# Unread products on TensorE in the setup and behind the score products of the first block of a language-model tower

**Profile.** How to read it: one execution, slowest core, us unless ns; L and a number is a source line. 1 busy time by engine, 2 the same in 40 slices (tenths; PEclk the granted TensorE clock), 3 DMA queues, 4 the chain that set the end, 5 groups by cost and what they waited for, 6 DMA issues and landing times.

```text
span 939.7 us, 19767 instructions
## 1 busy us (share of the span) xinstructions
PE 898.3 (96%) x5588; PEld 718.8 (76%) x5588; DVE 575.1 (61%) x1896; ACT 511.8 (54%) x1596; POOL 379.9 (40%) x382
## 2 busy tenths in 40 slices
PE   4578999999999999999999999999999999999998
PEld 2456878878787887878788887878787787878766
DVE  3455847557474756758475675847567484756643
ACT  2366656646464664646466464646656454565621
POOL 1233344425344442534444253444435343444412
PEclk9558999999999999999999999999999999999999
DMA  5344012040301204030120403022030402113000
GB/s 178 76 149 112 19 49 63 15 96 13 77 20 49 61 14 95 14 78 17 51 59 14 95 14 87 10 60 48 25 85 14 95 11 58 40 27 83 12 12 23
DMA packets 28773, 49.77 MB, mean 53 GB/s; under 512 B 7521, under 2 KB 14689, under 8 KB 28749
## 3 DMA queue, kind: packets, MB, share of 16 engines
q1 hardware_dynamic: 27660, 48.17, 20.2%
q0 software_dynamic: 1088, 1.31, 0.9%
HBM read 9.60 MB, written 8.39 MB: 19 GB/s over the span
## 4 chain that ended last, share of the span: by engine, by line
PE 92%; DVE 2%; ACT 2%; SPq 1%; issue 1%; DMA 1%; POOL 0%; ACTq 0%; DVEq 0%; POOLq 0%
PE ps_vec L1086 19%; PE ps_acc L1127 19%; PE ps_t L1011 10%; PE ps_acc L1098 9%; PE ps_vec L1052 9%; PE ps_s L1002 7%; PE ps_o L1030 4%; PE ps_vec L940 3%; PE ps_vec L1044 2%; PE ps_o L1066 2%; PE ps_turn L940 2%; PE ps_o L1117 1%; PE ps_turn L1117 1%; PE ps_turn L1030 1%; DMA q_stack<-q_l 1%
## 5 line engine op out<-in xcount | busy, mean ns | idle before, releaser
L372 POOL TENSOR_TENSOR work<-work,row_inv 128x768 f32<-128x768 f32 x128 | 188.5, 1472 | 191.5 <-DVE row_inv L710 191.4
L498 ACT COPY work<-ps_t 128x512 f32<-128x512 f32 x192 | 113.5, 591 | 89.8 <-PE ps_t L1011 88.7
L487 ACT ACTIVATE work<-ps_s,row_min 128x128 f32<-128x128 f32 x256 | 94.3, 368 | 116.6 <-PE ps_t L1011 66.2
L700 DVE CUSTOM_DVE_ANT_0 ps_s<-ps_s,mask 128x128 f32<-128x128 f32 x256 | 74.4, 290 | 109.3 <-PE ps_s L1002 105.7
L1011 PE MATMUL ps_t<-ident,work 128*128 128x128 f32 x768 | 121.0, 281 | 4.6 <-ACT work L498 2.6
L1002 PE MATMUL ps_s<-k_stack,q_stack 96*128 96x128 f32 (+1 forms) x512 | 112.2, 306 | 12.5 <-ACT work L489 7.3
L1002 PEld LDWEIGHTS ps_s<-k_stack,q_stack 96*128 96x128 f32 x512 | 89.6, 196 | 42.8 <-ACT work L489 14.5
L489 ACT ACTIVATE work<-ps_s,row_min 128x256 f32<-128x256 f32 x256 | 120.4, 470 | 0.0
L703 DVE CUSTOM_DVE_ANT_0 ps_s<-ps_s,mask 128x256 f32<-128x256 f32 x256 | 118.9, 464 | 0.0
L394 POOL TENSOR_TENSOR shared_a<-route,v_sum 128x1024 f32<-128x1024 f32 x32 | 62.0, 1937 | 124.9 <-DVE v_sum L767 124.9
L1011 PEld LDWEIGHTS ps_t<-ident,work 128*128 128x128 f32 x768 | 93.5, 144 | 23.2 <-issue 6.2
(11 more groups left out here) (151 smaller groups left out, 1981.3 us busy)
## 6 DMA issues: line engine op xcount, KB each, us to landing
q_stack<-q_h SPq DMA_DIRECT2D x128, 128.0 KB, 2.4
q_stack<-q_l SPq DMA_DIRECT2D x64, 128.0 KB, 2.4
out<-shared_a SPq DMA_DIRECT2D x32, 256.0 KB, 2.0
k_stack<-k_h SPq DMA_DIRECT2D x128, 32.0 KB, 1.8
shared_a<-a_t SPq DMA_DIRECT2D x2, 1024.0 KB, 5.9
k_stack<-k_l SPq DMA_DIRECT2D x64, 32.0 KB, 1.9
shared_a<-b_t SPq DMA_DIRECT2D x2, 1024.0 KB, 5.4
work<-w_q SPq DMA_DIRECT2D x1, 1024.0 KB, 5.7
```

The source lines that it names most:

```text
L372: nc.gpsimd.tensor_tensor(pair, pair, scale.unsqueeze(3).broadcast_to([P, 2, 3, P]), ALU.mult).then_inc(norm_ready, 1)
L487: nc.scalar.activation(expo[:, g, 0:P], ps_s[:, h % 2, 0:P], ACT.Exp, scale=-1.0, bias=row_min[:, c, g, 0:1], accum_out=row_sum[:, c, g, 0:1])
L498: nc.scalar.copy(dst.rearrange("p g q -> p (g q)"), ps_t[:, :]).then_inc(prob_ready, 1)
L700: nc.vector.tensor_tensor_reduce(out=ps_s[:, h % 2, 0:P], in0=ps_s[:, h % 2, 0:P], in1=mask[:, P:S], scale=1.0, scalar=LARGEST, op0=ALU.ad ...
```

**Timings so far.**

| what | before |
|---|---|
| median of 3 runs (lowest to highest) | 941.19 us (940.6 to 941.22) |
| the profiled execution: its time, its span | 941.52 us, 939.7 us |
| busy share of the span: PE, DVE, ACT, POOL | 96%, 61%, 54%, 40% |
| TensorE's share of the chain that ended last | 92% |
| first product of the setup, first score product of block 0 | 9.00 us, 37.49 us |

**Computes.**

```python
h = (emb[x] @ W + b) * sqrt(512)
n = layernorm(h)
q, k, v = heads(n @ Wq, 16), heads(n @ Wk, 4), heads(n @ Wv, 4)    # 32 wide, 4 query heads share a key head
w = softmax(causal(q @ k.T / sqrt(32) + alibi))
h = h + (w @ v) @ Wo
n = layernorm(h)
vecs = einsum('arh,bsh->bsar', A, n)                    # 64 arrows of rank 16
routes = one_hot(top_k(norm(vecs), 4)).sum(-2) / 4
v = einsum('bsa,bsar->bsr', routes, vecs)
h = h + n @ Wf.T + bias + einsum('bsa,ajr,bsr->bsj', routes, B, v)
```

**Modification.** A 128 x 512 tile of ones is written by VectorE as its first instruction (in memory that block 0's feed-forward part uses later). TensorE multiplies it by itself, into PSUM banks whose contents are not read before they are written anew: 12 times ahead of the first product of the setup, 2, 3 and 5 times behind its three steps, and once behind each of the 16 score products of block 0. Nothing else is changed.

```diff
--- before.py
+++ after.py
@@ -137,6 +137,8 @@
         xt_l = sb("xt_l", [P, TT, DC, P], F32R)
         ut_h = sb("ut_h", [P, RC, P], F32R)
         ut_l = sb("ut_l", [P, RC, P], F32R)
+
+        filler = ut_l[:, 0:4, :].rearrange("p c s -> p (c s)")
         arrows = sb("arrows", [P, NA + TOPK])
         top8 = sb("top8", [P, 8])
         struck = sb("struck", [P, NA + TOPK])
@@ -146,6 +148,7 @@
         passed = sem("passed")
         const_pool = sem("const_pool")
         const_dve = sem("const_dve")
+        filler_in = sem("filler_in")
         idx_in = sem("idx_in")
         small_in = sem("small_in")
         qkv_in = sem("qkv_in")
@@ -893,6 +896,7 @@
                 if attn:
                     o_lo(b, 3)
 
+            nc.vector.memset(filler.bitcast(F32), 1.0).then_inc(filler_in, 1)
             for m in (we_h, we_l, m_h, m_l, et_h, et_l, e2_h, e2_l):
                 nc.vector.memset(m[64:P, :].bitcast(F32), 0.0)
             nc.vector.memset(arrows[:, NA:NA + TOPK], LARGEST).then_inc(const_dve, 1)
@@ -925,6 +929,11 @@
 
         @block.tensor
         def _(pe):
+            def fill(dst, n):
+
+                for _ in range(n):
+                    nc.tensor.matmul(dst, filler[:, 0:P], filler, start=True, stop=True)
+
             def free(*users):
 
                 for s, b, per, k in users:
@@ -1002,6 +1011,9 @@
                     mm = nc.tensor.matmul(ps_s[:, h % 2, t * S:t * S + n], q_stack[0:STACK, c, g, t, :],
                                           k_stack[0:STACK, c, 0:n], start=True, stop=True)
                 mm.then_inc(s_done, 1)
+                if isinstance(b, int) and b == 0:
+
+                    fill(ps_acc[:, :], 1)
 
             def weight_turn(b, c, j):
                 pe.wait_ge(norm_ready, b * (HEADS // 2) + 2 * c + min(j, 1) + 1)
@@ -1285,22 +1297,27 @@
                     out_chunk(b, 0, 1)
                     out_chunk(b, 1, 1)
 
+            pe.wait_ge(filler_in, 1)
+            fill(ps_s[:, 0, :], 12)
             pe.wait_ge(const_pool, 7)
             pe.wait_ge(set_dve, 4)
             for c in range(DC):
                 mm = nc.tensor.transpose(ps_turn[:, c * P:c * P + EA], wc[0:EA, c * P:(c + 1) * P], ident[0:EA, 0:EA])
             mm.then_inc(set_pe, 1)
+            fill(ps_s[:, 0, :], 2)
             pe.wait_ge(set_act, 2)
             for c in range(DC):
                 mm = nc.tensor.matmul(ps_acc[0:EA, 0:EA], wc_t[:, c, 0:EA], wc_t[:, c, 0:EA],
                                       start=(c == 0), stop=(c == DC - 1))
             mm.then_inc(set_pe, 1)
+            fill(ps_s[:, 0, :], 3)
             pe.wait_ge(qkv_in, 48)
             for bank, cols, w in ((0, 0, w_query), (1, 0, w_key), (1, KD, w_value)):
                 for c in range(DC):
                     mm = nc.tensor.matmul(ps_vec[0:EA, bank, cols:cols + w.shape[2]], wc_t[:, c, 0:EA], w[:, c, :],
                                           start=(c == 0), stop=(c == DC - 1))
             mm.then_inc(set_pe, 1)
+            fill(ps_s[:, 0, :], 5)
             pe.wait_ge(set_dve, 6)
             iteration(-1)
             iteration(0)
```

**Forecast.** The prediction saw the change act only in the first 85 us, where TensorE waits for others, mostly at clock 0.50. Setup near 0 and first block about -1.5 us gave 939.5 us, range 935.0 to 944.0 us.

**Outcome.** Change in run time: +0.24%.

The changed kernel took 943.3 us (median of 12 runs, 940.46 to 943.64) against 940.9 us of the kernel before on the same chip: 1.0024 times as long, with a 95% interval of 1.0015 to 1.0033. It is slower, by 2.4 us in the medians. The profiled execution's span is 941.7 us after 939.7 us.

The account below looks back on a forecast made before the run.

Parts of the forecast that it names:

- about half of the block's fills fall into waits and half delay the chain: First block: of sixteen fills, 7.2 us at half clock, half fall into exponential waits; the rest delay the chain 2 to 4 us.
- the clock would rise in three or four more stretches of the block: First block: stretches 70 to 90% busy come close to full, the clock rises there, each giving back 1 to 1.5 us.
- The term of 3 to 6 us: First block: time given back by three or four more stretches with a risen clock, 1 to 1.5 us each.
- The forecast of a gain by a higher clock: First block: higher clock gives back more than the fills on the chain cost, in sum about -1.5 us.
- What a full clock brings after its fills are paid for: First block: if the clock holds at full through most of it, the chain loses up to 8 us, for 933 us.
- The setup was put at nothing: Setup: full pace gives back about 1.9 and 1.0 us, less memset and fills; between -1.7 and +1.5 us, likeliest near 0.
- The upper end: Setup: the largest loss allowed in its sum, +1.5 us.
- The return: Setup: full pace from the start of the three-product step would give back about 1.9 us.
- the likeliest case of the prediction: Setup: its price and its gain sum to near 0.
- The strongest way to the other side: Clock stays at half; fills on the chain (4 us) and setup's price (1.5 us) bring nothing: 946.5 us; chance of slower 0.27.

**Why the prediction was wrong.**

The prediction was 939.5 us, a little faster; the kernel became 0.24% slower, 943.3 after 940.9 us. The main cause is that one unread product (a fill) behind each score product of the first block did not bring TensorE's clock up: the granted clock was 0.55 and 0.66 in the block's two halves where it had been 0.58 and 0.67. So half of these products were paid for on the chain at half pace, eight of sixteen, 3.34 us, and the clock gave nothing back. In the profiled execution the first block became 3.25 us longer, 2.0 us of it up to the first residual product (the one that opens the sum of the block's input and its attention) and 1.25 us behind it, where the last rise of the clock came at 84.9 instead of 80.0 us. The unread products in the setup add about as much to the measured loss: with the block's alone the kernel was slower by 0.10% (0.01 to 0.19), with the setup's alone by 0.12% (0.03 to 0.21), and with both by 0.24% (0.15 to 0.33).

- **That about half of the block's fills fall into waits and half delay the chain, 2 to 4 us, held.** Eight of the sixteen stand on the chain that ended last, 3.34 us, and the runs bear it out: with the setup's fills and only the eight off the chain the ratio to the kernel before was 1.0012, the same as with the setup's fills alone; with only the eight on the chain it was 1.0025, the same as the full change within the noise.
- **That the clock would rise in three or four more stretches of the block, each worth 1 to 1.5 us, is the step that failed.** The term of 3 to 6 us that it gave back came to nothing. The granted clock rose three times between the first score product and 85 us, before and after, and the last time almost 5 us later: in the kernel before the stretches from 37.5 to 60 and from 60 to 85 us had 0.58 and 0.67, in the changed one 0.55 and 0.66. The prediction took stretches that were 70 to 90% busy to come close enough to full with one more product each. They did not: TensorE still waited 0.47 to 1.00 us for the exponentials before four of the score products up to 53.4 us, and from 38 to 53 us it was busy for 11.9 of 15 us (10.1 before) at 0.50 throughout. It was not so in every execution: with the block's products alone, three of eleven runs had a mean granted clock of 0.980 to 0.982 and took 941.1 to 941.5 us, the four slowest 0.972 to 0.976 and 943.0 to 944.2 us.
- **The mechanism itself exists, one fill further on.** With two products behind each score product, and none in the setup, the pause closed, the clock stood at 0.99 from 42.5 to 60 us, and the kernel was faster than the one before, 939.08 against 941.12 us (0.10 to 0.28% faster). The forecast of a gain by a higher clock was right in kind and wrong for the number of products in this change.
- **What a full clock brings after its fills are paid for was put too high.** The prediction allowed 8 us if the clock held through most of the block. With it held, by two products behind each score product, the block took 50.57 instead of 52.15 us. The exponentials of ScalarE and the normalisation of GpSimd stand on that chain and took as long as before (0.46 us for two exponentials, 1.48 us for a normalisation), and the fills that hold the clock stand on it too: 7.3 us of them by the chain of that kernel, part of it time that would else have been waited.
- **The setup was put at nothing, between a gain of 1.7 and a loss of 1.5 us; with its fills alone the kernel was 0.12% slower, about 1 us.** The upper end was below the prediction's own terms: a memset of 0.5 us and three fills of up to 1.4 us make 1.9 us if nothing comes back. In the profiled execution of the change the price was that: the memset at the head of the chain (0.65 us) and the fills between the steps (five on the chain, 2.15 us, some of them where TensorE would have waited) put off the three-product step by 1.94 us. The return was as forecast too, 1.88 us (5.19 after 7.07 us), and the setup came out even. It depends on when the clock comes back: behind the first twelve fills TensorE stands idle for 2.9 us or more, and the clock falls. In another execution of this setup, with other fills in the block, the clock came back 2.7 us later, the step took 6.32 us, and block 0 began 1.40 us later than in the kernel before. In the five profiles that have these fills, block 0 began at 37.53, 37.53, 37.80, 38.77 and 38.89 us; in the three without, at 37.36, 37.49 and 37.52 us. So the likeliest case of the prediction came in two of five. And the start of the block is not all: with the setup's fills alone, block 0 began 0.31 us later, had made that up at its first residual product (0.20 us ahead of before), and lost 1.13 us behind it, with the last rise of the clock at 82.4 instead of 80.0 us. The prediction had no term for fills that move the clock's later rises; what sets their moment stays open.
- **The strongest way to the other side was named rightly:** the clock stays at half, and the fills on the chain and the setup's price are paid for nothing. Its 946.5 us were too many: in the profiled execution the setup got its price back, and a wait of 1.3 us for late transfers later in the kernel before did not come up after the change. Whether that wait comes up does not hang on the fills alone: of the seven kernels with fills two showed one of 0.6 us in that part and five none.

**What to carry to other kernels.**

Products that only keep TensorE's clock up paid off here when they closed the pauses for long enough to bring the clock to full; fewer of them cost their own time wherever they stood on the chain. So read from the timeline how long the pauses are that remain behind each filler, and look at the granted clock of the stretch, not at the busy share alone. Fillers ahead of an idle stretch are a poor bet: here the clock fell again behind 2.9 us or more of idleness, just ahead of the work that should profit or during it (the twelve of them were not tried without the others). A product at full pace is worth only what the other engines on the chain leave of it. And a change of a few microseconds early on can move the clock's later rises, so look for them over the whole stretch up to the point where the clock stays up.

**What the runs showed of the hardware.**

- **The less busy stretch had the higher clock.** With two fills and none in the setup the granted clock was 0.99 from 42.5 to 60 us, and TensorE was busy for 11.45 of the 17.5 us; in the changed kernel it was busy for 13.63 of them, at 0.57. What differed was also the stretch ahead: from 37.5 to 42.5 us TensorE was busy for 4.93 us in the one and for 4.50 us in the other. (The stretches do not hold the same work: behind each score product stand two unread products in the one and one in the other.) Once the clock has risen the same products take about half the time, two unread products 0.47 us of the chain after 0.85 us, so the busy share falls, and here the clock stayed up all the same.
- **The granted clock of the profile is not to be trusted before its first change.** It reads 1.00 from 0 to 20 us in the kernel before, where weight loads of like products follow each other at 0.85 us and then, from about 15 us, at 0.43 us. The Trainium skill, "TensorE: Matmul & The Clock Gate", section "What's actually happening", says that "the default state is throttled, and activity releases the throttle"; the pitch in this trace agrees. In its section "Seeing it yourself" the same page of the Trainium skill warns that recorded clock events on this chip were seen to be unreliable; the stretch up to 15 us, read as 1.00 and run at half pace, fits that warning, but whether a record was lost there this trace does not show.
- **The same setup gets its clock at different moments in different executions.** The clock came back at 13.2 us in the changed kernel and at 15.8 us in the one with the setup's fills and only the eight fills off the chain, and the three-product step took 5.19 and 6.32 us. The Trainium skill, "TensorE: Matmul & The Clock Gate", section "What's actually happening", says that the chip's look at TensorE's activity runs freely and is not started by the kernel, so that the moment varies from run to run, by half a microsecond to either side; these two traces agree that it varies, but they lie 2.7 us apart, and they do not show the reason.
